# A third of 104 tiles fetched row by row, part of it by ScalarE, in a graph kernel paced by gathers

## The chip, the cores and the metric

The kernel runs on one core of a Trainium2 chip. The metric is device time in microseconds for one execution, the median of the runs; each comparison uses runs on the same chip.

## The reference

Two graph layers run on 12,500 nodes with 96 channels and 412,500 edges, sorted by destination. `src` and `dst` are the edges' ends.

```python
e = relu(edge_weight1 @ W_l0 + b_l0) @ W_l1 + b_l1
for l in (0, 1):                       # two convolutions: conv0, conv1
    msg = relu(h[src] + e)
    h = h + segment_sum(msg, dst)
    h = relu(relu(relu(h @ W_l_0 + b) @ W_l_1 + b))
x = layernorm(x + h)
# second layer ("last")
node_feat = batchnorm(relu(x @ W_node + b_node))
edge_feat = batchnorm(relu(edge_attr_4 @ W_edge + b_edge))
message = batchnorm(relu(concat(x[src], x[dst], edge_feat) @ W_msg + b_msg))
x = layernorm(x + segment_sum(message, dst) + node_feat)
```

## The kernel before

The edges are padded to 124 slabs of 26 tiles of 128 edges. `edge_pass` goes over all edges three times: conv0 (table `x_rows`), conv1 (`h1_rows`), last (`p_rows`). A pass has 31 iterations (`ITERS`) of four slabs (`V`), that is 104 tiles. A slab is cut into seven chunks of four tiles (the seventh has two), 28 chunks per iteration.

For each tile the source rows of its 128 edges, 384 bytes each, must be brought from the table in HBM into the slab's buffer `got[j]` (the profile calls them `early_got` for slabs 0 and 1 and `conv_got` or `last_got` for 2 and 3; `early_idx` holds the indices). POOL does it with one indirect DMA per tile (`gather`, line 289). Two of the 104 tiles are left out of POOL's list (`HAND`: tile 23 of slab 3 and of slab 2): SyncE brings them row by row in `fetch_rows`, 16 rows at a time. It reads 16 byte offsets from `hand_i` into registers (line 619) and issues one DMA of 384 bytes for each (line 623), 256 rows per iteration in shares by slab. Before a tile's rows may be written it waits until VectorE has added the rows of the iteration before (semaphore `add`). The offsets are made once, in conv0's preparation: two columns of the index input are loaded, turned on TensorE, multiplied by 384 on VectorE and stored in HBM (`hand_at`); SyncE loads 128 of them per tile and iteration (line 598).

A chunk's work is a chain over the engines. TensorE forms the hidden layer (line 636) and in conv1 also the edge features (642); ScalarE applies the relus (649, 655); in conv1 VectorE takes the features' statistics (721); TensorE multiplies (`ps_pre`, 1359); VectorE adds the gathered rows (734); ScalarE writes the message's first bf16 part (675); VectorE subtracts it (682), ScalarE casts the second part (688), VectorE makes the third (693); TensorE sums by destination with a one-hot matrix (699). Two banks of `ps_pre` alternate. `staged` writes the order out by hand: in step q each engine runs its plan's stages on chunk q minus the stage's lag. ScalarE's order in a step is: relu of chunk q, relu of the features of q, second part of q-2, message of q-1, then at the end of a slab loads for later slabs (582, 591, 286). VectorE's is: third part of q-3, one-hot and subtraction of q-2, statistics of q, addition of q-1. From iteration 8 on in conv0 and conv1, the stages of a node layer are set beside the steps of these plans, two rounds per iteration.

POOL waits in two ways. Ahead of each chunk it waits until the buffer's rows of the iteration before were added. And in `close` it waits at the first tile of a chunk for TensorE's segment sum of the fifth chunk before, and at the third tile for the product of the second chunk before; in conv0 this holds from iteration 6 on, in the other passes throughout.

In conv0 slabs 0 and 1 of iteration 0 are gathered during the preparation. Conv0 also splits the edge attributes in pieces: `load_piece` and `store_parts` are SyncE's, at the start and the end of an iteration.

Of the kernel before, what the change touches and what calls it, by code (L numbers as in the profile page):

```python
# [66 lines left out]
def hand_rows(tiles, j):  # L67

    return [(HAND[h], h, lo, hi) for h in range(tiles) for at, lo, hi in HAND[h][2] if at == j]

# [99 lines left out]
def gnn_kernel(nc, a, out):  # L170
# [22 lines left out]
    with ctx:  # L193
# [32 lines left out]
        fits = sb("fits", [1, 1], I32)  # L226
        hand_i = [sb(f"hand_i{h}", [1, P], I32) for h in range(len(HAND))]
# [34 lines left out]
        hand_at = nc.dram_tensor("hand_at", (len(HAND), ITERS * P), I32, kind="Internal").ap()  # L262
# [11 lines left out]
        early["handin"] = nc.alloc_semaphore("early_handin")  # L274
# [40 lines left out]
        class Preparation:  # L315


            def __init__(self, where):
# [14 lines left out]
                self.hand_c = [sb(f"hand_c{h}", [P, ITERS], I32, where) for h in range(len(HAND))]  # L333
                self.hand_f = [sb(f"hand_f{h}", [P, ITERS], F32, where) for h in range(len(HAND))]
                self.hand_n = [sb(f"hand_n{h}", [ITERS, P], I32, where) for h in range(len(HAND))]
# [25 lines left out]
            def load_hand_nodes(self, sp):  # L361
                for n, (slab, t, _) in zip(self.hand_c, HAND):
                    src = a["src_t"].rearrange("(k v) p t -> v t p k", v=V)[slab, t].unsqueeze(2)
                    sp.dma_start(n[:].unsqueeze(2), src, allow_slow_non_contiguous=True).then_inc(early["handin"], 16)

            def hand_numbers(self, v, sem):
                v.wait_ge(early["handin"], 16 * len(HAND))
                for n, f in zip(self.hand_c, self.hand_f):
                    v.tensor_copy(f[:], n[:]).then_inc(sem, 1)

            def turn_hand_nodes(self, pe, numbers, ident_in, sem, banks):
                pe.wait_ge(ident_in, 16)
                pe.wait_ge(numbers, len(HAND))
                for f, bank in zip(self.hand_f, banks):
                    pe.transpose(bank, f[:], ident[:]).then_inc(sem, 1)

            def hand_places(self, v, turned, sem, banks):
                v.wait_ge(turned, len(HAND))
                for n, bank in zip(self.hand_n, banks):
                    v.tensor_scalar(n[:], bank, float(4 * C), None, ALU.mult).then_inc(sem, 1)  # L380

# [4 lines left out]
            def load_cols(self, act, s):  # L386
                act.wait_ge(s["set_dst"], 16)
                act.wait_ge(s["set_near"], 16 * len(self.near_halves))
                act.dma_start(sums[0:C, :], a["x_cols"]).then_inc(early["cols"], 16)

            def products(self, pe, s, base_bank, count_bank, hand_banks):
# [5 lines left out]
                self.turn_hand_nodes(pe, s["hand_f"], s["ident"], s["hand_t"], hand_banks)  # L397

            def windows(self, v, s, base_bank, count_bank):
# [58 lines left out]
                go(v.memset(sums[C:C + 2, :], 1.0))  # L458
# [4 lines left out]
        def edge_pass(name, table, y=None, split_edges=False, stats=False, last=False):  # L463
# [12 lines left out]
            with ExitStack() as st:  # L476
# [79 lines left out]
                if split_edges:  # L556
                    base_bank, count_bank = ps["e"][0][:, 0:S], ps["e"][0][:, S:S + 4]
                    hand_banks = [ps["e"][0][0:ITERS, 4 + (h + 1) * P:4 + (h + 2) * P] for h in range(len(HAND))]
# [8 lines left out]
                NEAR = 6  # L567

                def left(k, q):

                    return Q * k + q - 1

# [27 lines left out]
                def store_hand_places(sp):  # L600
                    sp.wait_ge(s["hand_made"], len(HAND))
                    for h, n in enumerate(prep.hand_n):
                        sp.dma_start(hand_at[h:h + 1, :].rearrange("o (k p) -> (o k) p", p=P), n[:]).then_inc(s["hand_kept"], 16)
                    for x in (h1_all, p_all):
                        sp.dma_start(x[NPAD:NPAD + 1, :], ones[0:1, 0:C]).then_inc(s["hand_kept"], 16)
                    sp.wait_ge(s["hand_kept"], 16 * (len(HAND) + 2))

                def fetch_rows(sp, k, j, final):

                    for (slab, t, _), h, lo, hi in hand_rows(HANDS, j):  # L610
                        sp.wait_ge(s[f"hand_idx{h}"], 16 * (k + 1))
                        sp.nop(nofuse=True)
                        if not opening(k):
                            sp.wait_ge(s["add"], Q * (k - 1) + NC_ * slab + t // CH + 1)
                        sp.nop(nofuse=True)
                        to = got[slab][:].bitcast(U8)
                        for at in range(lo, hi, BATCH):
                            end = min(at + BATCH, hi)
                            _, places = nc.values_load_multi_w_load_instructions(
                                hand_i[h][0:1, at:end], engines=(mybir.EngineType.SP,), min_val=0, max_val=4 * C * (NPAD - 1),  # L620
                                skip_runtime_bounds_check_because="src names rows of the table, and the padding its last one")
                            for p, place in zip(range(at, end), places):
                                sp.dma_start(to[p:p + 1, 4 * t * C:4 * t * C + ROW_B],
                                             bytes_of[bass.ds(place, ROW_B)].unsqueeze(0)).then_inc(s[f"hand{h}"], 16)
                        if hi == P and not final:
# [117 lines left out]
                def prepare(v):  # L743
                    if not split_edges:
# [24 lines left out]
                    if split_edges:  # L769
                        go, done = chain(v, s["wcut"])  # L770
                        for i in range(2):
                            for c, (bank, at) in enumerate(cuts):
                                v.wait_ge(s["wx"], c + 1)
                                v.wait_ge(s[f"wp{i}"], c + 1)
                                v.tensor_tensor(bank, bank, w_p[i][:, at], ALU.subtract).then_inc(s[f"wrest{i}"], 1)
                        prep.hand_numbers(v, s["hand_f"])
# [15 lines left out]
                        prep.hand_places(v, s["hand_t"], s["hand_made"], hand_banks)  # L792
                        v.wait_ge(s["const"], 16 * (len(consts) - 1))
# [3 lines left out]
                        v.wait_ge(s["cols"], 16)  # L797
# [447 lines left out]
                def sync_windows(sp):  # L1245
                    if split_edges:
                        store_hand_places(sp)
                    for h in range(HANDS):
                        load_hand(sp, h, 0)
# [12 lines left out]
                    if split_edges:  # L1262
# [3 lines left out]
                        sp.wait_ge(s["eout"], 48 * ITERS)  # L1266

# [35 lines left out]
                def gpsimd_windows(gp):  # L1303
                    def close(k, q, i):


                        if i == 0:
                            sem, count = "seg", Q * k + q - 4 - (6 if opening(k) else 0)
                        elif i == 2:
                            sem, count = "pre", Q * k + q - 1 - (4 if opening(k) else 0)  # L1310
                        else:
                            return
                        if not opening(k) or count > 0:
                            gp.wait_ge(s[sem], count)
                            gp.nop(nofuse=True)

                    def body(k, near=False):
                        for j in range(V):
                            for g, (_, end) in enumerate(GROUPS):
# [7 lines left out]
                                for i, t in enumerate(pool_tiles(HANDS, j, g)):  # L1327
                                    if near:
                                        close(k, NC_ * j + g, i)
                                    gather(gp, table, got[j], idx[j], t, s[f"got{j}{g}"])  # L1330
                    body(0, near=not split_edges)
                    if split_edges:
                        with gp.Fori(1, NEAR) as k:
                            body(k)
                    with gp.Fori(NEAR if split_edges else 1, ITERS) as k:
                        body(k, near=True)
# [713 lines left out]
```

## Time and profile before

| | us |
|---|---|
| median of 2 runs | 12,002.9 |
| lowest, highest | 11,993.37, 12,012.42 |
| profiled execution, its own time | 11,993.72 |
| its span, first to last instruction | 11,991.9 |

The profile is of one execution, so durations and counts are held against 11,993.72. Busy time counts work on the engines; the issue of a DMA, a register read and a semaphore wait stand under the sequencer of the engine (ACTq, SPq). "Idle before" is the engine's idle time ahead of an instruction, with what ended it; "issue" means that nothing shown ended it.

### The profile page before, as it was taken

The numbers are of one execution on the slowest core, as the hardware profiler recorded it, in microseconds if no ns is written. First come the engines' busy times: TensorE is split into PE (matmuls) and PEld (weight loads), VectorE is DVE, ScalarE is ACT, GpSimd is POOL, SyncE is SP. The second block draws the span as 40 slices with busy tenths as digits, with TensorE's granted clock in tenths as the row PEclk, the third lists the DMA queues.
The fourth block names the chain that finished last, engine by engine and source line by source line (L and its number), as shares of the span: only waits on it lengthen the run. The fifth ranks groups of instructions, "written<-read, shape, count | busy, mean of one in ns | idle before, by whom it ended". The sixth has DMA issues, their size and how long they took to land. (4 is left out here: it accounts for less than half of the span.)

```text
span 11991.9 us, 212456 instructions
## 1 busy us (share of the span) xinstructions
PE 9507.6 (79%) x34166; PEld 6792.5 (57%) x34166; DVE 7503.8 (63%) x15608; ACT 4927.0 (41%) x11021; POOL 8981.4 (75%) x9539
## 2 busy tenths in 40 slices
PE   5877777777777888899999999977777777777777
PEld 4655555555555555566666666655555555555555
DVE  5544444444444555666666666667777777777777
ACT  3333333333333344444444444444444444444444
POOL 7777777777777777777777777767777777777776
PEclk9999999999999655555555555555555555555555
DMA  4222222222222222222222222222222222222222
GB/s 97 49 49 48 51 49 49 50 49 49 50 49 49 67 52 52 52 58 56 57 58 56 57 57 57 57 52 53 53 54 55 54 54 54 54 55 54 55 54 56
DMA packets 631635, 653.35 MB, mean 54 GB/s; under 512 B 464056, under 2 KB 464785, under 8 KB 629842
## 3 DMA queue, kind: packets, MB, share of 16 engines
q0 software_dynamic: 303552, 466.86, 18.7%
q10 hardware_dynamic: 171912, 128.24, 4.3%
q1 hardware_dynamic: 155014, 48.38, 1.9%
q14 instruction: 1110, 9.09, 0.3%
q8 instruction: 47, 0.77, 0.0%
HBM read 604.81 MB, written 39.47 MB: 54 GB/s over the span
## 5 line engine op out<-in xcount | busy, mean ns | idle before, releaser
L1359 PE MATMUL ps_pre<-w_e,conv_hid 97*128 97x96 f32 x12896 | 3270.3, 433 | 1058.4 <-DVE conv_part L693 1044.7
L1359 PEld LDWEIGHTS ps_pre<-w_e,conv_hid 97*128 97x128 f32 x12896 | 2874.9, 327 | 1798.2 <-issue 1283.6
L1359 PE MATMUL ps_pre<-last_w_q,last_hid 128*128 128x96 f32 x6448 | 1627.0, 432 | 1042.5 <-issue 783.5
L1359 PEld LDWEIGHTS ps_pre<-last_w_q,last_hid 128*128 128x128 f32 x6448 | 1440.1, 327 | 1430.7 <-issue 1285.9
L675 ACT ACTIVATE conv_part<-ps_pre 128x384 bf16<-128x384 f32 x1736 | 815.9, 470 | 3259.6 <-DVE ps_pre L734 3249.6
L289 POOL DMA_INDIRECT early_got<-p_rows,early_idx x1612 | 1521.7, 944 | 521.3 <-issue 447.7
L289 POOL DMA_INDIRECT early_got<-h_rows,early_idx x1612 | 1526.1, 947 | 513.2 <-issue 457.2
L699 PE MATMUL ps_win<-conv_part,conv_hot 128*112 128x288 bf16 x6448 | 1905.1, 446 | 1.5 <-DVE conv_part L693 1.3
L289 POOL DMA_INDIRECT early_got<-in_x_rows,early_idx x1612 | 1524.2, 946 | 496.2 <-issue 447.2
L289 POOL DMA_INDIRECT last_got<-p_rows,early_idx x1550 | 1463.7, 944 | 472.7 <-issue 421.8
L289 POOL DMA_INDIRECT conv_got<-h_rows,early_idx x1550 | 1462.7, 944 | 472.7 <-issue 425.1
L289 POOL DMA_INDIRECT conv_got<-in_x_rows,early_idx x1550 | 1462.4, 943 | 472.7 <-issue 422.0
L734 DVE TENSOR_TENSOR ps_pre<-ps_pre,early_got 128x384 f32<-128x384 f32 x1302 | 698.0, 536 | 1528.7 <-DMA early_got<-in_x_rows,early_idx 628.7
L649 ACT ACTIVATE conv_hid<-ps_hid 96x512 f32<-96x512 f32 x1736 | 971.9, 560 | 966.5 <-PE ps_hid L636 632.5
L699 PEld LDWEIGHTS ps_win<-conv_part,conv_hot 128*112 128x112 bf16 x6448 | 1292.3, 215 | 79.0 <-DVE conv_part L693 3.4
L734 DVE TENSOR_TENSOR ps_pre<-ps_pre,conv_got 128x384 f32<-128x384 f32 x868 | 465.9, 537 | 1325.0 <-DMA conv_got<-in_x_rows,early_idx 780.3
L636 PE MATMUL ps_hid<-conv_row,w_hid 12*96 12x512 bf16 x1736 | 1085.8, 625 | 60.1 <-DMA conv_row<-w_parts 53.2
L1504 DVE TENSOR_TENSOR conv_hot<-ps_own,rel 128x448 bf16<-128x448 f32 x1736 | 1013.3, 584 | 41.2 <-PE ps_win L699 27.6
L688 ACT CAST conv_part<-ps_pre 128x384 bf16<-128x384 f32 x1736 | 790.1, 455 | 491.4 <-DVE ps_pre L682 473.1
L699 PE MATMUL ps_win<-last_part,last_hot 128*112 128x291 bf16 x3224 | 964.0, 450 | 1.0 <-DVE last_part L693 0.9
L721 DVE BATCH_NORM_STATS2 conv_parts<-conv_feat 96x6 f32<-96x512 f32 x868 | 564.9, 651 | 629.5 <-ACT conv_feat L655 620.4
L693 DVE TENSOR_TENSOR conv_part<-ps_pre,conv_part 128x384 bf16<-128x384 f32 x1736 | 905.2, 521 | 60.7 <-issue 53.0
(260 smaller groups left out, 10566.3 us busy)
## 6 DMA issues: line engine op xcount, KB each, us to landing
conv_got<-in_x_rows SPq DMA_DIRECT2D x7936, 0.4 KB
conv_got<-h_rows SPq DMA_DIRECT2D x7936, 0.4 KB
last_got<-p_rows SPq DMA_DIRECT2D x7936, 0.4 KB
conv_row<-ea_parts ACTq DMA_DIRECT2D x372, 84.5 KB
last_row<-ea_parts ACTq DMA_DIRECT2D x372, 84.5 KB
early_got<-in_x_rows,early_idx POOLq DMA_INDIRECT x1612
early_got<-h_rows,early_idx POOLq DMA_INDIRECT x1612, 2.5
early_got<-p_rows,early_idx POOLq DMA_INDIRECT x1612
```

The lines of the kernel that those rows point to most:

```text
L289: gp.indirect_dma_start(to[:, t * C:(t + 1) * C], None, table, bass.IndirectOffsetOnAxis(index[:, t:t + 1], 0)).then_inc(sem, 16)
L636: pe.matmul(ps["hid"][0][0:HC, 0:nt * P], w_hid[:], row[r][AT:AT + K, t0 * P:(t0 + nt) * P], start=True, stop=True).then_inc(s["hid"], 1)
L649: act.activation(hid[b][0:C, 0:nt * P], ps["hid"][0][0:C, 0:nt * P], ACT.Relu).then_inc(s["rhid"], 1)
L675: act.activation(part_of(q, 0, nt)[:, :, 0:C], m3, ACT.Relu).then_inc(s["part0"], 1)
L688: act.copy(part_of(q, 1, nt)[:, :, 0:C], tiles_of(ps["pre"][b], nt, C)).then_inc(s["part1"], 1)
L693: v.tensor_tensor(part_of(q, 2, nt)[:, :, 0:C], tiles_of(ps["pre"][b], nt, C), part_of(q, 1, nt)[:, :, 0:C], ALU.subtract).then_inc(s["par ...
L699: return pe.matmul(bank[0:W, 0:3 * M].rearrange("p (i c) -> p i c", i=3), hot_b[:, t * W:(t + 1) * W], parts, start=start, stop=stop)
L721: v.bn_stats(parts[:, c * 6:(c + 1) * 6], feat[b][:, 0:nt * P]).then_inc(s["bn"], 1)
L734: v.tensor_tensor(at, at, got[j][:, t0 * C:(t0 + nt) * C], ALU.add).then_inc(s["add"], 1)
L1359: mm = pe.matmul(ps["pre"][q % 2][:, t * C:(t + 1) * C], hid[q % 2][0:P if last else C1, t * P:(t + 1) * P], w_q[j % U][:, c * C:(c + 1) * ...
L1504: v.tensor_tensor(hot[q % 2][:, 0:nt * W].rearrange("p (t w) -> p t w", w=W), iota[:, 0:W].unsqueeze(1).to_broadcast([P, nt, W]), rel[:, b ...
```

## The change

- Three tiles are taken from POOL in conv0 and conv1: tile 15 of slab 2 joins (chunk 17 of 28). The last pass keeps two.
- SyncE brings rows 0 to 27 of the third tile, ahead of its other rows of an iteration, and reads 32 numbers at a time instead of 16. ScalarE brings the other 100: four rows in each of 25 steps (18 to 27 for the next iteration, 0 to 14 of the same), behind the message and the loads, ahead of the next step's relus. Before every fifth of these it reads 20 offsets into registers; at step 18 it waits for the new offsets first. In iteration 0 SyncE brings 40 of these rows.
- The offsets no longer come from `hand_at`. Per tile and iteration SyncE loads 128 numbers straight from the index input (one column, 4 bytes each), and VectorE multiplies them by 384 right after the tile's addition. The transposes, the table and its loads go.
- POOL no longer waits for TensorE (`close` is gone).
- In conv0's preparation the cutting of the weights moves ahead, the load of the node columns moves behind ScalarE's stores, and the memset of two rows of `sums` becomes two DMAs. VectorE's last iteration is written out.

```diff
-BATCH = 16
-HAND = [(V - 1, 23, ((1, 0, 32), (2, 32, 96), (3, 96, P))), (2, 23, ((0, 0, 64), (1, 64, P)))]
-HAND_OF = {"conv0": 2, "conv1": 2, "last": 2}
+BATCH = 32
+HAND = [(V - 1, 23, ((1, 0, 32), (2, 32, 96), (3, 96, P))), (2, 23, ((0, 0, 64), (1, 64, P))), (2, 15, ())]
+HAND_OF = {"conv0": 3, "conv1": 3, "last": 2}
+ACT_LO = 28
+ACT_AHEAD, ACT_UNTIL, ACT_AT_ONCE, ACT_BATCH = 18, 15, 4, 20
...
+def hand_rows(tiles, j, first):
+    rows = [(h, lo, hi) for h in range(tiles) for at, lo, hi in HAND[h][2] if at == j]
+    if tiles == len(HAND) and j == 0:
+        rows.insert(0, (tiles - 1, 0, ACT_LO + (ACT_AT_ONCE * (NC_ * V - ACT_AHEAD) if first else 0)))
+    return rows
+
+def act_rows(q):
+    turns = [*range(ACT_AHEAD, Q), *range(ACT_UNTIL)]
+    if q not in turns:
+        return range(0)
+    lo = ACT_LO + ACT_AT_ONCE * turns.index(q)
+    return range(lo, lo + ACT_AT_ONCE)
...
                 def load_hand(sp, h, k):
-                    sp.dma_start(hand_i[h][:], hand_at[h:h + 1, bass.ds(k * P, P)]).then_inc(s[f"hand_idx{h}"], 16)
+                    slab, t, _ = HAND[h]
+                    numbers = a["src_t"].rearrange("(k v) p t -> v t k p", v=V)[slab, t]
+                    sp.dma_start(hand_n[h][:].unsqueeze(2), numbers[bass.ds(k, 1), :].unsqueeze(2),
+                                 allow_slow_non_contiguous=True).then_inc(s[f"hand_idx{h}"], 16)
+
+                def hand_places(v, h, k):
+                    v.wait_ge(s[f"hand_idx{h}"], 16 * (k + 1))
+                    v.tensor_scalar(hand_i[h][:], hand_n[h][:], float(4 * C), None, ALU.mult).then_inc(s[f"place{h}"], 1)
+
+                def place_rows(eng, h, rows, places):
+                    slab, t, _ = HAND[h]
+                    to = got[slab][:].bitcast(U8)
+                    for p in rows:
+                        eng.dma_start(to[p:p + 1, 4 * t * C:4 * t * C + ROW_B],
+                                      bytes_of[bass.ds(places[p], ROW_B)].unsqueeze(0)).then_inc(s[f"hand{h}"], 16)
...
+                def wait_place(eng, h, k):
+                    slab, t, _ = HAND[h]
+                    eng.wait_ge(s[f"place{h}"], k + 1)
+                    eng.nop(nofuse=True)
+                    if not opening(k):
+                        eng.wait_ge(s["add"], Q * (k - 1) + NC_ * slab + t // CH + 1)
+                    eng.nop(nofuse=True)
...
-                    def close(k, q, i):
-                        if i == 0:
-                            sem, count = "seg", Q * k + q - 4 - (6 if opening(k) else 0)
-                        elif i == 2:
-                            sem, count = "pre", Q * k + q - 1 - (4 if opening(k) else 0)
...
+                    def bring_rows(k, q):
+                        rows = act_rows(q)
+                        if not rows:
+                            return
+                        h = len(HAND) - 1
+                        if q == ACT_AHEAD or (q == 0 and opening(k)):
+                            wait_place(act, h, k)
+                        if (rows[0] - ACT_LO) % ACT_BATCH == 0:
+                            act_places.update(read_places(mybir.EngineType.Activation, h, rows[0], rows[0] + ACT_BATCH))
+                        place_rows(act, h, rows, act_places)
...
                     plan += [(2, lambda k, q: second_part(act, q, q % 2, Q * k + q)), (1, message), (1, next_rows), (2, next_idx)]
+                    if HANDS == len(HAND):
+                        plan += [(0, next_singles)]
...
                         add_gathered(v, j, q, q % 2, Q * k + q)
+                        if not closing(k):
+                            for h in here:
+                                hand_places(v, h, k + 1)
```

## Rows read from the trace of the kernel before

**Rows 1.** The page, totals by engine: busy us, share of the span, instructions.

```profile
PE 9507.6 (79%) x34166; PEld 6792.5 (57%) x34166; DVE 7503.8 (63%) x15608; ACT 4927.0 (41%) x11021; POOL 8981.4 (75%) x9539
```

**Rows 2.** Windows, one ms of each pass: length, then busy us (x instructions) by engine, clock, DMA share.

```profile
1000.00:2000.00 1000.00, 768.91 (x2796) 561.47 (x2794) 472.08 (x998) 328.43 (x713) 755.70 (x802) 1.00 0.23 49
5000.00:6000.00 1000.00, 915.50 (x3157) 631.83 (x3157) 639.81 (x1426) 446.89 (x986) 756.12 (x800) 0.50 0.26 57
8000.00:9000.00 1000.00, 741.41 (x2747) 539.27 (x2748) 769.01 (x1474) 478.44 (x1120) 751.00 (x796) 0.50 0.25 53
```

**Rows 3.** Groups on POOL, 200 to 760 us, then 1,000 to 2,000: count, busy, mean ns, idle before.

```profile
L289 POOL DMA_INDIRECT conv_got<-in_x_rows,early_idx x241 | 227.4, 943 | 73.5 <-issue 72.0 <-DVE ps_pre L734 1.5
...
L289 POOL DMA_INDIRECT conv_got<-in_x_rows,early_idx x386 | 364.2, 943 | 117.7 <-issue 103.7 <-PE ps_win L699 6.4 <-PE ps_pre L1359 6.4
```

**Rows 4.** Windows of VectorE's line 734 alone, the addition of gathered rows: busy us (x count).

```profile
221.20:669.90 448.70, 59.92 (x112) 1.00 0.24 49
2055.20:2564.60 509.40, 60.26 (x113) 1.00 0.23 49
4008.10:4111.20 103.10, 14.36 (x28) 0.50 0.23 51
5131.00:7685.20 2554.20, 298.99 (x561) 0.50 0.26 57
```

**Rows 5.** Waits of VectorE, conv1 from 5,130 to 7,685 us: us in total, times, longest.

```profile
DVE conv_parts L721 <- ACT conv_feat L655: 447.8, 373, 1.9
...
DVE ps_pre L734 <- DMA conv_got<-h_rows,early_idx: 122.5, 100, 2.6
DVE ps_pre L734 <- DMA early_got<-h_rows,early_idx: 77.3, 86, 1.8
```

**Rows 6.** Waits of POOL for TensorE, whole span.

```profile
POOL early_got L289 <- PE ps_pre L1359: 88.7, 270, 4.3
POOL early_got L289 <- PE ps_win L699: 74.7, 234, 2.5
```

**Rows 7.** Timeline of SyncE's queue in conv1: start, us, line, what, count.

```profile
5037.30 37.81 SPq L623 DMA_DIRECT2D conv_got<-h_rows  x96
5075.16 0.24 SPq L598 DMA_DIRECT2D hand_i<-hand_at  x1
5094.81 35.17 SPq L623 DMA_DIRECT2D conv_got<-h_rows  x79
```

**Rows 8.** Line 619, SyncE's read of 16 numbers: duration ns min/median/max.

```profile
L619 SPq TENSOR_LOAD <-hand_i x1488: 1130/1228/1492, 99.9 to 11869.1; - x186
```

**Rows 9.** Timeline of all engines, first iteration of conv1: start, us, what, [idle before].

```profile
4048.82 9.16 SPq L623 DMA_DIRECT2D conv_got<-h_rows  x25
...
4049.15 0.57 DVE L734 TENSOR_TENSOR ps_pre<-ps_pre,early_got 128x384 f32<-128x384 f32 x1 [0.70 <-PE ps_pre L1359]
...
4052.81 0.57 DVE L734 TENSOR_TENSOR ps_pre<-ps_pre,early_got 128x384 f32<-128x384 f32 x1 [0.51 <-PE ps_pre L1359]
...
4053.41 0.49 ACT L675 ACTIVATE conv_part<-ps_pre 128x384 bf16<-128x384 f32 x1 [1.72 <-DVE ps_pre L734]
...
4054.28 0.59 ACT L649 ACTIVATE conv_hid<-ps_hid 96x512 f32<-96x512 f32 x1 [0.39 <-PE ps_hid L636]
...
4055.50 0.69 DVE L721 BATCH_NORM_STATS2 conv_parts<-conv_feat 96x6 f32<-96x512 f32 x1 [0.66 <-ACT conv_feat L655]
...
4056.11 0.35 DVE L734 TENSOR_TENSOR ps_pre<-ps_pre,early_got 128x192 f32<-128x192 f32 x1
...
4056.54 0.96 ACTq L582 DMA_DIRECT2D conv_row<-w_parts  x3
```

**Rows 10.** Timeline of ScalarE, same iteration: three loads of the features' rows.

```profile
4064.86 1.21 ACTq L591 DMA_DIRECT2D conv_row<-ea_parts  x3
```

**Rows 11.** Line 1409, ScalarE's read of 7 numbers in the last pass: ns min/median/max.

```profile
L1409 ACTq TENSOR_LOAD <-head_i x124: 1140/1734/1887, 7987.3 to 11873.1; - x124
```

**Rows 12.** Waits of ScalarE, conv1 from 5,130 to 7,685 us.

```profile
ACT conv_part L675 <- DVE ps_pre L734: 853.4, 555, 3.4
```

More of the change, by code:

```diff
@@ L226, in gnn_kernel @@
         fits = sb("fits", [1, 1], I32)
+        hand_n = [sb(f"hand_n{h}", [1, P], I32) for h in range(len(HAND))]
         hand_i = [sb(f"hand_i{h}", [1, P], I32) for h in range(len(HAND))]
@@ new lines, in place_rows, with read_places @@
+                def place_rows(eng, h, rows, places):
[4 more added lines that the diff above has]
+                                      bytes_of[bass.ds(places[p], ROW_B)].unsqueeze(0)).then_inc(s[f"hand{h}"], 16)
+                def read_places(engine, h, lo, hi):
+                    _, places = nc.values_load_multi_w_load_instructions(
+                        hand_i[h][0:1, lo:hi], engines=(engine,), min_val=0, max_val=4 * C * (NPAD - 1),
+                        skip_runtime_bounds_check_because="src names rows of the table, and the padding its last one")
+                    return dict(zip(range(lo, hi), places))
@@ L617, in fetch_rows @@
                         for at in range(lo, hi, BATCH):
                             end = min(at + BATCH, hi)
[L619 to L624, printed above, removed]
@@ L625, in fetch_rows @@
-                        if hi == P and not final:
+                            place_rows(sp, h, range(at, end), read_places(mybir.EngineType.SP, h, at, end))
+                        if last_share(j, h) and not final:
                             load_hand(sp, h, k + 1)
@@ L743, in prepare @@
                 def prepare(v):
+                    if split_edges:
+                        go, done = chain(v, s["wcut"])
+                        for i in range(2):
+                            for c, (bank, at) in enumerate(cuts):
+                                v.wait_ge(s["wx"], c + 1)
+                                v.wait_ge(s[f"wp{i}"], c + 1)
+                                v.tensor_tensor(bank, bank, w_p[i][:, at], ALU.subtract).then_inc(s[f"wrest{i}"], 1)
                     if not split_edges:
@@ L1246, in sync_windows @@
                     if split_edges:
[L1247 to L1249 removed]
+                        for x in (h1_all, p_all):
+                            sp.dma_start(x[NPAD:NPAD + 1, :], ones[0:1, 0:C]).then_inc(s["rim"], 16)
+                    else:
+                        for h in range(HANDS):
+                            load_hand(sp, h, 0)
                     def body(k, late, final=False):
@@ L1326, in body @@
                                     continue
-                                for i, t in enumerate(pool_tiles(HANDS, j, g)):
-                                    if near:
-                                        close(k, NC_ * j + g, i)
+                                for t in pool_tiles(HANDS, j, g):
                                     gather(gp, table, got[j], idx[j], t, s[f"got{j}{g}"])
[L1331 to L1336, printed above, removed]
+                    repeat(gp, ITERS, body)
                 def tensor_windows(pe):
@@ L1537, in vector_windows @@
                         plan += [(0, add_constants), (2, lambda k, q: add_squares(v, q, q % 2, Q * k + q))]
+                    if not split_edges:
+                        for h in range(HANDS):
+                            hand_places(v, h, 0)
                     staged(v, ITERS, Q, plan, ahead=(lambda k: split_piece(v, k)) if split_edges else None,
-                           start=START, side=node_stages(v))
+                           start=START, side=node_stages(v), final=True)
                 NW = TILES
@@ L1712, in _ @@
                         prep.loads(sp, s)
+                        for h in range(HANDS):
+                            load_hand(sp, h, 0)
                         sp.dma_start(w_f[:], a["w_nat"].rearrange("o p i -> (o p) i")).then_inc(s["wf"], 16)
@@ L1783, in _ @@
                         prep.windows(v, s, base_bank, count_bank)
+                        for h in range(HANDS):
+                            hand_places(v, h, 0)
                     prepare(v)
```

99 lines of the change are left out of this document (29 added, 70 removed).

## The prediction

> **Terms.** A pass handles 31 iterations of 4 slabs of 26 tiles, so 104 tiles in 28 chunks per iteration; a "step" is one chunk. The passes are conv0, conv1 and last, about a third of the span each.
>
> **What bounds the kernel now.** I read first the totals [rows 1]: TensorE shows the most busy time, 79%, and POOL 75%. Totals don't name a bound, so I went to three equal stretches, one in each pass [rows 2]. Busy time of TensorE goes 769, 916, 741 us per ms and that of VectorE 472, 640, 769, with the work of each pass; only POOL's count stands still: 802, 800 and 796 gathers. Grouped by operation [rows 3], a gather takes 0.943 us and has 73.5/241 = 0.305 us of "issue" ahead of it, which is no wait but POOL's own gap, so POOL's pitch is 1.248 us and it never rests. 102 gathers x 1.248 = 127.3 us per iteration, x 31 x 3 = 11,838 us of the span of 11,992; the remaining 154 us are start, two changes of pass and the finish.
>
> Does the compute chain follow close behind? The additions of gathered rows (one per step) tell [rows 4]. Early in conv0, where POOL is ahead, 112 of them, four iterations, take 448.7 us: the chain's own pace there is 112 us per iteration. Steady conv0: 113 in 509.4, 127 per iteration, POOL's pace. Conv1's first iteration, again with POOL ahead: 28 in 103.1. Late conv1, where the node stages run beside: 561 in 2,554, or 127.5. How much of that is spare? There VectorE waited 122.5 + 77.3 = 200 us for gathers in 20 iterations [rows 5], so only 10 us per iteration; the chain alone would need some 117.5. TensorE's 916 us per ms (117 per iteration) say the same. Conv0 has 15 us spare or more, early conv1 some 24, late conv1 10.
>
> **Part 1, the third tile.** Tile 15 of slab 2 leaves POOL's list in conv0 and conv1: 31 x 2 gathers x 1.248 = **-77.4 us**, as long as nothing else sets the pace. POOL's iteration becomes 126.1 us.
>
> **Part 2, POOL's waits for TensorE.** In conv0's iterations 1 to 5 these waits were absent, and the gap was 0.305 us; later, with them, 117.7/386 = 0.305 [rows 3]. So a satisfied wait costs nothing. What stalls they caused is bounded by the waits on TensorE [rows 6]: the two groups with any stall above 0.3 us give 88.7 + 74.7 - 504 x 0.304 = 10 us. The price lies between 0 and -10 us; I take 0, nearest to the 0.305 pair. What they no longer do is stop POOL when the chain falls behind for some steps.
>
> **Part 3, SyncE.** It brings 28 more rows, 284 instead of 256. 96 rows, with five reads of numbers between them, took 37.81 us [rows 7]; with a read at 1.228 us [rows 8], a row alone is (37.81 - 6.14)/96 = 0.33. 28 rows cost 9.2 us; reading 32 at a time makes nine reads of 16, 8.6 us saved. Net zero, and SyncE idles from 5075.4 to 5094.8 in that iteration, 19 us [rows 7]. The extra rows stand first in the turn and wait for the addition of chunk 17; behind them are the rows of the second tile, which wait for chunk 19 anyway. Hidden; with that cover gone, 9 us per iteration. Each of its three loads of numbers per iteration now gathers 128 single numbers: one issue, today 0.24 [rows 7], of ScalarE's loads up to 0.40 [rows 10]: at most 1 us per iteration more, in the same idle time.
>
> **Part 4, VectorE.** Three multiplications of 128 numbers on one partition per iteration. The nearest row is the addition over 192 numbers on all partitions, 0.35 us [rows 9]: up to 1 us per iteration, hardly under half of it, against 10 us spare; I take 0. Each waits for a load that was issued after the tile's last row of the turn before; queued behind is VectorE's next step, and ScalarE's and SyncE's rows wait for it. That load has most of an iteration's lead for the third tile.
>
> **Part 5, ScalarE**, the part that can hurt. In 25 of 28 steps it issues four rows right behind the message activation and ahead of the next step's two relus; five times per iteration a read of 20 numbers precedes them. A row's issue: three loads of ScalarE take 0.96 us, 0.32 each [rows 9], much like SyncE's row; the long end is three in 1.21, 0.40 each [rows 10]. So four rows are 1.28 us (to 1.6), a read 1.23 (SyncE's [rows 8]) to 1.73 (ScalarE's, in the last pass [rows 11]), together 38 to 49 us per iteration of ScalarE's own sequence. Its idle time before the message, waiting for the addition, is 853.4 us in 20 iterations, 43 each [rows 12], which is where the rows fall; but they delay what stands behind them.
>
> Take the step at 4053 [rows 9]. The message starts at 4053.41, the first relu at 4054.28; the second relu and the statistics on VectorE (4055.50 to 4056.19) hang on it, and right behind them runs the next addition, at 4056.11. With 1.28 us of rows from 4053.46 on, the relu can't start before 4054.8, and the addition moves by 0.5 us. The step before shows where it's free: there the addition waited 0.51 us for TensorE. So an ordinary step of four tiles loses nothing; three of seven steps in a slab do: the one into the two-tile chunk 0.5; the one that already has 0.96 us of loads, about 0.6; the one with 1.21 us of loads, about 1.4. Four slabs: 10 us, less 1.5 for the three steps without rows. The five reads add 1.2 us each, 6. That's an estimate of 14.5 us per iteration of conv1, 132 in its late part when added to 117.5. Against it: after a late step TensorE already has the hidden products done, and the next can be as short as the 3.66 us from 4049.15 to 4052.81 [rows 9], where POOL's four gathers take 4.99; an estimated third to half is made up, and POOL, no longer held, keeps its lead. That leaves 125 to 132, and I take **127.5**, unchanged from now. In early conv1 the chain has 103 + 14.5 = 118, under 126.1: there POOL still sets the pace. In conv0 the statistics and the second relu are absent; ScalarE's rows meet no user before the next step, and the chain has 112 plus little. POOL sets the pace.
>
> Here a rule of the Trainium skill speaks against the change. What the rows show: while ScalarE issued three loads in 0.96 us, SyncE issued 25 rows and a read in 9.16 us [rows 9], its usual pitch; neither slowed the other. Perfetto Trace Analysis, section "DMA Instruction — HWDGE (DVE, Sync)", says that the block that makes the descriptors is locked for one sequencer's exclusive use, so a second issuer waits inside its issue time. By that rule alone a row on ScalarE could wait for one of SyncE's; what that would make of the time is rival (c).
>
> **Part 6, preparation and pass changes.** The transposes of numbers go, a long memset becomes a DMA, loads move. POOL gathers two slabs beside the preparation and the chain makes up 15 us per iteration, so a start some microseconds earlier or later is absorbed: 0. At the changes of pass POOL waits for the chain's tail, as now: 0.
>
> **Sum**, against the profiled execution's own 11,993.7 us: conv0 31 x -1.248 = -38.7; conv1's first nine iterations -11.2; its other 22 at 127.5, 0; everything else 0. That's -50, so 11,944. The median of the two runs, 12,002.9, lies 9 us above the profiled one, and the two differ by 19; I give the forecast as **11,945 us**, 0.5% under that median.
>
> **Rivals.**
> (a) POOL sets the pace everywhere and its few stalls go too: -77 - 10, **11,905**. For it: 43 us of idle on ScalarE against 38 of new issue. Against: the addition's spare in late conv1 is 10 us, not 43.
> (b) Slower: ScalarE's chain becomes the bound in late conv1, nothing is made up: 132 instead of 127.5, 22 x 4.5 = +99 - 50 = +49, **12,045**. It decides from the point where the rows cost the chain more than its 10 us of spare; above 1.28 us for four rows every further 0.1 us adds about 2.5 us per iteration, some 55 us in all. For it: VectorE already waits 447.8 us for the second relu in that stretch [rows 5]. Against: those steps are partly hidden by gathers.
> (c) The rows of the two issuers wait for each other: every row on ScalarE waits for an issue of SyncE's, 0.24 us [rows 7], 24 us per iteration, so late conv1 at about 151.5 and early at 142: 22 x 24 + 9 x 15 - 39 = +624, **12,620**. Against: the 9.16 us row.
> (d) The third tile lands late, so that VectorE waits for it instead of for a gather and nothing is won: **12,000**. Its last rows go out at step 14 and are needed at 17, three steps or 13 us later; against a row's issue of 0.32 us that's ample.
>
> **How the numbers follow.** Forecast 0.55; (a) 0.17; (b) 0.20; (c) 0.04; (d) 0.04. The range leaves out (c) and the upper part of (b): 11,900 to 12,070. A measurement of this kernel can tell about 2% (240 us) from no change: faster by more than that needs more than POOL gives, 0.01; slower is (c) and an upper tail of (b) with reads at 1.73 us and rows at 0.40, 0.05; within 0.94.
>
> **What the new profile would show.** 9,424 gathers at a gap of 0.305 us; 101 gathers, 126.1 us, per iteration in conv0. In late conv1, the waits of VectorE for gathers shrink from 10 us per iteration towards zero, and its waits for the second relu grow. I'm wrong if conv0's iteration isn't 126, if a row on ScalarE costs far from 0.32 us, or if late conv1's iteration lies outside 126 to 132.

## The result and the profile after

The changed kernel takes **12,266.5 us** (12,262.97 and 12,270.07) against 12,002.9: the ratio is **1.0227, 95% interval 1.0211 to 1.0244**. Forecast were 11,945 us and a range to 12,070. The change made the kernel slower by some 270 us, in one pass, by a mechanism that the prediction names, at a size it did not expect.

Where the time went is read from the starts of the additions (one per step, 28 per iteration; line 741 after, line 734 before). From conv0's first addition to conv1's: 3,902 us before, 3,872 after, and the first comes 7 us earlier. From conv1's first to the last pass's: 3,996 before, **4,309** after. From there to the end: 3,989 and 3,983. So 38 us are won up to conv1, 313 lost in conv1, and some 6 won behind it.

The page's totals after, as in [rows 1], and POOL's groups from 1,000 to 2,000 us, as in [rows 3] (count, busy, mean ns, idle before):

```profile
PE 9547.4 (78%) x34164; PEld 6788.5 (55%) x34164; DVE 7484.6 (61%) x15851; ACT 4873.5 (40%) x11021; POOL 8920.9 (73%) x9477
```

```profile
L307 POOL DMA_INDIRECT early_got<-in_x_rows,early_idx x416 | 392.5, 943 | 126.9 <-issue 123.0 <-DVE ps_pre L741 4.0
L307 POOL DMA_INDIRECT conv_got<-in_x_rows,early_idx x385 | 363.3, 944 | 117.6 <-issue 114.5 <-DVE ps_pre L741 3.1
```

POOL's work fell by 62 instructions, its pitch stayed (0.943 + 126.9/416 = 1.248 us). The totals show no new bound. The windows of the addition show it, as in [rows 4] (us, busy x count, clock, DMA share, GB/s): four iterations of early conv0, ten of steady conv0, four of early conv1, sixteen of late conv1.

```profile
334.30:823.10 488.80, 60.27 (x112) 1.00 0.24 49
2288.80:3549.90 1261.10, 150.67 (x280) 1.00 0.24 50
4231.60:4743.60 512.00, 58.49 (x112) 0.50 0.25 53
5554.80:7810.80 2256.00, 234.30 (x448) 0.50 0.24 52
```

Per iteration that's 122.2, 126.1, 128.0 and **141.0**; before, early conv0 had 112 and late conv1 127.5 [rows 4]. TensorE's granted clock is 1.00 (2.4 GHz) and then 0.50 (1.2 GHz) in the same passes as before [rows 4], so it is not what changed. Late conv1 is where the loss lies: 13.4 us in each of some 21 iterations, 281 of the 313; most of the rest is conv1's first iteration, 134 us after 106.7.

What ends VectorE's waits in late conv1, 20 iterations from 5,131 to 7,952 us, to be held against [rows 5] (us, times, longest):

```profile
DVE conv_parts L728 <- ACT conv_feat L662: 1056.0, 501, 4.4
...
DVE ps_pre L741 <- PE ps_pre L1347: 51.3, 78, 0.7
```

The waits for gathers are gone from the list. VectorE waits 53 us per iteration for ScalarE's second relu, where it was 22. One step of late conv1 that carries three loads beside its rows: ScalarE, its queue (ACTq) and VectorE's two instructions in the loop (start, us, what, idle before):

```profile
5842.66 0.49 ACT L682 ACTIVATE conv_part<-ps_pre 128x384 bf16<-128x384 f32 x1 [0.93 <-DVE ps_pre L741]
...
5842.74 1.22 ACTq L607 DMA_DIRECT2D conv_got<-h_rows  x4
...
5844.10 1.19 ACTq L586 DMA_DIRECT2D conv_row<-ea_parts  x3
...
5845.45 0.59 ACT L656 ACTIVATE conv_hid<-ps_hid 96x512 f32<-96x512 f32 x1 [2.29 <-issue]
...
5845.94 0.58 ACT L662 ACTIVATE conv_feat<-ps_feat 96x512 f32<-96x512 f32 x1
...
5846.56 0.69 DVE L728 BATCH_NORM_STATS2 conv_parts<-conv_feat 96x6 f32<-96x512 f32 x1 [1.41 <-ACT conv_feat L662]
...
5847.17 0.54 DVE L741 TENSOR_TENSOR ps_pre<-ps_pre,early_got 128x384 f32<-128x384 f32 x1
...
5847.75 0.49 ACT L682 ACTIVATE conv_part<-ps_pre 128x384 bf16<-128x384 f32 x1 [0.85 <-DVE ps_pre L741]
```

Read it as a ring: the message starts, behind it four rows, behind these three loads, then the two relus, the statistics, the addition, and the next message. The rows go out 0.08 us after the message starts, and from there on each starts about when the one above it ends. So in such a step most of the rows' 1.22 us is added to the step: it takes 5.18 us here and 4.02 in the run rows_ahead below, where the rows stand elsewhere (means of 16 iterations). Steps with rows alone are shorter; five of them take 3.83 to 4.08.

The prices of the new instructions (ns min/median/max): the reads of numbers, line 612, and ScalarE's rows in conv1, line 607.

```profile
L612 SPq TENSOR_LOAD <-hand_i x810: 562/2112/2339, 52.7 to 12130.0; - x162
L612 ACTq TENSOR_LOAD <-hand_i x306: 1424/1437/1801, 94.6 to 8133.0; - x153
...
L607 ACTq MOVE conv_got<-h_rows x3060: 29/29/38, 3966.1 to 8153.8; - x192
L607 ACTq DMA_DIRECT2D conv_got<-h_rows x3060: 234/235/557, 3966.2 to 8153.9; - x192
```

A row on ScalarE has a median pitch of 0.324 us and a read of 20 numbers takes 1.437, both as estimated (0.32; 1.23 to 1.73). But SyncE's read of 32 takes 2.11 us, not the 1.23 of 16.

### The profile page after: what moved, and what is told of

It reads as the page before. It is cut to its first block and busy times, and to the rows that moved or that the text cites. A ratio compares the mean times of both kernels' runs of the same rounds, so it can differ in the third digit from the quotient of the medians.

```text
span 12261.2 us, 221564 instructions
## 1 busy us (share of the span) xinstructions
PE 9547.4 (78%) x34164; PEld 6788.5 (55%) x34164; DVE 7484.6 (61%) x15851; ACT 4873.5 (40%) x11021; POOL 8920.9 (73%) x9477
## 5 line engine op out<-in xcount | busy, mean ns | idle before, releaser
L307 POOL DMA_INDIRECT conv_got<-h_rows,early_idx x1519 | 1434.8, 945 | 642.8 <-issue 625.8
L307 POOL DMA_INDIRECT conv_got<-in_x_rows,early_idx x1519 | 1433.3, 944 | 463.7 <-issue 455.8
L689 DVE SCALAR_TENSOR_TENSOR ps_pre<-ps_pre,conv_part 128x384 f32<-128x384 f32 x1736 | 912.4, 526 | 0.1
```

The costliest lines, as they stand in the source:

```text
L307: gp.indirect_dma_start(to[:, t * C:(t + 1) * C], None, table, bass.IndirectOffsetOnAxis(index[:, t:t + 1], 0)).then_inc(sem, 16)
L689: v.scalar_tensor_tensor(out=m3, in0=m3, scalar=0.0, in1=part_of(q, 0, nt)[:, :, 0:C], op0=ALU.max, op1=ALU.subtract).then_inc(s["rem"], 1)
```

## Experiments

**Theory T:** the loss is the issue time of ScalarE's rows and reads in conv1's ring of message, relus, statistics and addition. **Rivals:** POOL without its waits harms the chain (W); VectorE's multiplications or their loads hold it (V); the two queues hold each other up (L). The experiments' columns, from windows of the same stretches, are us per iteration.

| run | median us | ratio to before, 95% | conv0 early / steady | conv1 early / late |
|---|---|---|---|---|
| changed kernel | 12,266.5 | 1.0227 (1.0211–1.0244) | 122.2 / 126.1 | 128.0 / 141.0 |
| conv0_only | 11,942.7 | 0.9958 (0.9944–0.9972) | 122.9 / 126.1 | 127.3 / 127.4 |
| no_rows | 11,919.1 | 0.9937 (0.9922–0.9953) | 122.7 / 124.7 | 119.9 / 126.3 |
| rows_ahead | 11,906.0 | 0.9928 (0.9915–0.9942) | 122.2 / 126.1 | 120.0 / 126.5 |
| waits_back | 12,378.4 | 1.0322 (1.0306–1.0338) | 121.9 / 128.7 | 128.1 / 141.1 |
| fixed_places | 12,026.6 | 1.0026 (1.0016–1.0036) | 122.6 / 126.2 | 120.7 / 132.2 |
| rows_twice (1 run) | 13,239.0 | – | 122.5 / 126.1 | 162.2 / 172.8 |
| waits_no_sync | 12,326.4 | 1.0278 (1.0260–1.0295) | 113.2 / 128.5 | 128.4 / 141.1 |
| ahead_last | 11,870.5 | 0.9897 (0.9881–0.9914) | 122.2 / 126.1 | 120.6 / 126.5 |
| waits_off | 11,984.7 | 0.9993 (0.9984–1.0002) | 113.0 / 127.4 | 127.2 / 127.6 |
| two_rows | 11,967.2 | 0.9978 (0.9969–0.9987) | 122.3 / 124.3 | 119.2 / 128.9 |
| waits_no_rows | 12,033.8 | 1.0033 (1.0021–1.0045) | 122.7 / 126.1 | 126.2 / 126.2 |
| ahead_waits | 12,067.8 | 1.0063 (1.0048–1.0078) | 122.1 / 127.2 | 126.1 / 128.8 |

### Is it ScalarE's part? conv0_only and no_rows

```diff
-HAND_OF = {"conv0": 3, "conv1": 3, "last": 2}
+HAND_OF = {"conv0": 3, "conv1": 2, "last": 2}
```

> The third tile stays by single rows in conv0 alone; conv1 goes back to two tiles, keeping the new number loads, VectorE's multiplications and POOL without waits. Theory (T): the loss is the issue time of ScalarE's 100 rows and 5 reads of numbers in conv1, which lies in the loop message, two relus, statistics, addition, message; so conv1 returns to its 3,996 us and conv0 keeps its 38: 11,950 us, conv1's iteration 127.4. Rival (W): POOL without its waits for TensorE harms conv1's chain; then conv1's late iteration stays near 141, 12,230. Rival (V): the multiplications and the loads of single numbers hold VectorE; two of three remain, about two thirds of the 313 us, 12,160. Rival (L): the two queues' issues hold each other up; as T here, 11,950.

11,942.7, 7 us under T's number. Conv1 is back at 3,987 us with POOL unchecked and two of the three multiplications in place, so W and V are out as the cause of the 313 us. Conv0's 38 us stay won.

no_rows keeps the third tile off POOL's list in both passes (`ACT_EACH` is 0, `READS` false; in the first iteration SyncE brings `P - ACT_LO` rows more and ScalarE none):

```diff
-                        if (rows[0] - ACT_LO) % ACT_BATCH == 0:
+                        if READS and (rows[0] - ACT_LO) % ACT_BATCH == 0:
...
-                        place_rows(act, h, rows, act_places)
+                        place_rows(act, h, rows[:ACT_EACH], act_places)
...
-                v.wait_ge(s[f"hand{h}"], 16 * P * (k + 1))
+                v.wait_ge(s[f"hand{h}"], 16 * (P + (P if h < 2 else ACT_LO + 25 * ACT_EACH) * k))
```

> ScalarE issues neither rows nor reads; SyncE brings all 128 rows of the third tile in the first iteration, and from the second on 100 rows of that tile are left out (the old values stay), so the output is not the reference's. Waits, multiplications and number loads stay as in the changed kernel. T: POOL sets the pace of 126.1 us in both passes, conv1 takes 3,957 us instead of 4,309: 11,910. L: the same. W and V: ScalarE's part is not the cause, 12,200 or more.

11,919, 9 us over T's value, late conv1 at POOL's 126.3. ScalarE's rows and reads are the whole of conv1's loss.

### Amount or place? rows_ahead, fixed_places, rows_twice, two_rows

```diff
-    plan += [(2, lambda k, q: second_part(...)), (1, message), (1, next_rows), (2, next_idx)]
+    plan += [(2, lambda k, q: second_part(...))]
     if HANDS == len(HAND):
         plan += [(0, next_singles)]
+    plan += [(1, message), (1, next_rows), (2, next_idx)]
```

> ScalarE's rows and reads, same number, are issued ahead of the message activation instead of behind it, in the 0.85 to 1.1 us that it waits there for the addition. T: a step pays only what of 1.3 us stands over that wait, 0.2 to 0.45 us, and a read step 1.4 more; late conv1's iteration falls from 141 to 127 to 134, early to 126: 11,925 to 12,110. L, W, V: the place makes no difference, 12,265.

11,906, **0.9928 (0.9915 to 0.9942)**: with the same rows and reads on the same queue, standing ahead of the message instead of behind it, the kernel is faster than both, and faster than T's 11,925 to 12,110, which counted on the wait for the addition alone. L is out: it knows no place. So is the amount by itself, and so are the rows' transfers, which no_rows left out and which are all there. A step of the same stretch in this run:

```profile
5845.85 0.59 ACT L656 ACTIVATE conv_hid<-ps_hid 96x512 f32<-96x512 f32 x1 [0.39 <-issue]
...
5846.04 0.26 ACTq L607 DMA_DIRECT2D conv_got<-h_rows  x1
...
5846.35 0.58 ACT L662 ACTIVATE conv_feat<-ps_feat 96x512 f32<-96x512 f32 x1
...
5846.39 0.58 ACTq L607 DMA_DIRECT2D conv_got<-h_rows  x2
...
5846.82 0.48 ACT L695 CAST conv_part<-ps_pre 128x384 bf16<-128x384 f32 x1
...
5846.96 0.69 DVE L728 BATCH_NORM_STATS2 conv_parts<-conv_feat 96x6 f32<-96x512 f32 x1 [1.46 <-ACT conv_feat L662]
...
5847.05 0.23 ACTq L607 DMA_DIRECT2D conv_got<-h_rows  x1
...
5847.57 0.54 DVE L741 TENSOR_TENSOR ps_pre<-ps_pre,early_got 128x384 f32<-128x384 f32 x1
...
5848.23 0.49 ACT L682 ACTIVATE conv_part<-ps_pre 128x384 bf16<-128x384 f32 x1 [0.93 <-DVE ps_pre L741]
```

In program order the four rows stand behind both relus and the cast, yet the first goes out at 5846.04, while the first relu runs. ScalarE's queue had handed the three activations to the engine and went on; the rows are done at 5847.3, before the addition. Behind the message there is one activation to hide under instead of three. Worked out over all groups of rows from 5,700 to 7,500 us, 0.71 of 1.37 us lie under activations here, 0.27 of 1.36 in the changed kernel. The Trainium skill, page Advanced Engine Details and Errata, section "Sequencer and Instruction Queues", gives the loop behind this: the sequencer reads the next instruction and, if it is the engine's, pushes it into a queue, where it waits for its semaphores. The trace agrees, by these 0.71 us.

fixed_places:

```diff
-    if (rows[0] - ACT_LO) % ACT_BATCH == 0:
-        act_places.update(read_places(mybir.EngineType.Activation, h, rows[0], rows[0] + ACT_BATCH))
+    act_places.update({p: p * ROW_B for p in rows})
```

> ScalarE still issues its 100 rows per iteration behind the message, but reads no numbers: its rows come from fixed places of the table, so that part of the computation is another one. It prices the five reads of 20 numbers (1.437 us each on ScalarE in the changed kernel's trace, 7.2 us per iteration). T, all issue time lands in the loop: late conv1 141.0 - 7.2 = 133.8, early 127.8 - 7.2 = 120.6, in all 12,263 - 30 x 7.2 = 12,045. If the reads fall in idle time: 12,263. If the reads carry the loss (they stand in the steps that grew most, 1.5 to 3 us each): late conv1 back at 127 to 130, 11,920 to 11,980.

Late conv1 132.2, so the five reads cost 8.8 us per iteration, somewhat over their own 7.2; in all 12,027, where T gave 12,045. Without the reads alone, 7.2 of ScalarE's 39.6 us of issue per iteration, 240 of the 270 us come back.

rows_twice:

```diff
     place_rows(act, h, rows, act_places)
+    if stats:
+        place_rows(act, h, rows, act_places, twin)
...
-    v.wait_ge(s[f"hand{h}"], 16 * P * (k + 1))
+    v.wait_ge(s[f"hand{h}"], 16 * (P * (k + 1) + ((60 + 100 * k) if h == 2 and stats else 0)))
```

> In conv1 ScalarE issues each of its rows twice, the second time into a tile that nobody reads: 4 rows x 0.324 us = 1.30 us more in 25 steps, 32.4 us per iteration. T, all of it in the loop: late conv1 141.0 + 32.4 = 173.4, 13,265. If only the steps with loads pay, as the prediction reckoned (a third of the steps): late 141 + 11 to 15, 12,600 to 12,730.

Late conv1 172.8, 31.8 us more for 32.4 us more of issue; 13,239 in one run. From four rows on, nearly all of it lands. two_rows is no_rows with `ACT_EACH = 2` and the reads kept:

> ScalarE, behind the message as in the change, issues two rows per step instead of four, with the same five reads; SyncE brings all 128 rows in the first iteration of each pass, and from then on 50 rows of the third tile are left out. Theory M: ScalarE's and VectorE's loop is a second path beside the others, 100 us per iteration in late conv1 without rows (141.0 less 31.8 for 100 rows, as issuing them twice shows, less 8.8 for the reads, as leaving these out shows); the slower of that loop, POOL and TensorE sets the pace. Then 100 + 8.8 + 15.9 = 125, under POOL's 126.3: late conv1 at 126.3, 11,910 to 11,930. Rival: the rows add to the chain's 117.5 us, half of them 12 and the reads with them, 129 to 134: 11,980 to 12,090.

Late conv1 128.9, over M's 126.3 and just under the rival's 129; the 11,967 lie between the two ranges, so neither theory has it. From four rows to two 12.1 us go of the 16.2 that are taken out; M's straight line is too simple. The cost bends: nearly whole above four rows, three quarters of it between four and two. Below two no run tells, as POOL's 126.3 is near. The windows of late conv1 of these four, 16 iterations each (fixed_places, rows_twice, two_rows, rows_ahead):

```profile
5481.80:7596.70 2114.90, 235.00 (x448) 0.50 0.27 56
```

```profile
5938.80:8704.10 2765.30, 234.31 (x448) 0.50 0.20 42
```

```profile
5482.00:7544.00 2062.00, 235.98 (x448) 0.50 0.26 57
```

```profile
5464.50:7488.20 2023.70, 237.47 (x448) 0.50 0.26 58
```

### What are POOL's waits worth? waits_back, waits_off, waits_no_sync, waits_no_rows, ahead_waits

waits_back is the changed kernel with the `close` of before called ahead of the first and third gather of a chunk group again:

```diff
...
+    for i, t in enumerate(pool_tiles(HANDS, j, g)):
+        if near:
+            close(k, NC_ * j + g, i)
```

> The changed kernel with POOL's waits for TensorE put back as they were. T, L and V: 12,265 within 15 us, late conv1 at 141. W: conv1 recovers, 11,950 to 12,000.

12,378: **112 us slower** than the changed kernel, where no theory had it slower. Late conv1 stays at 141.1, so W is out again; 102 of the 112 are conv0's: 128.7 per iteration instead of 126.1 once the waits set in (its seventh iteration, as before). There POOL waits for TensorE, VectorE for ScalarE's copy of the edges' piece (ten iterations, 2,360 to 3,646 us):

```profile
POOL early_got L307 <- PE ps_pre L1369: 36.7, 36, 3.0
...
DVE conv_e_p L1306 <- ACT ps_e L1297: 47.2, 10, 4.8
```

waits_off is the kernel before with that call taken out:

> The kernel before, with nothing changed but POOL's waits for TensorE left out. Part 2 of the prediction alone: 0 to -10 us, 11,985 to 11,994; steady iterations 127.3 in conv0 and 127.5 in late conv1, as with the waits. Rival: the 2.5 us per iteration that the waits cost beside the third tile are there in the kernel before too, 25 iterations of conv0: 11,930.

11,984.7, ratio 0.9993 (0.9984 to 1.0002): in the kernel before the waits cost nothing that can be told.

waits_no_sync is waits_back with SyncE's share of the third tile left out:

```diff
-    rows.insert(0, (tiles - 1, 0, ACT_LO + (ACT_AT_ONCE * (NC_ * V - ACT_AHEAD) if first else 0)))
+    rows.insert(0, (tiles - 1, 0, ACT_LO + ACT_AT_ONCE * (NC_ * V - ACT_AHEAD) if first else 0))
```

> POOL's waits for TensorE put back, as in the run where they cost conv0 102 us, and SyncE's 28 rows of the third tile left out after the first iteration (the old values stay, the output is not the reference's). Theory S: SyncE's round of rows and of the edges' pieces sets conv0's early pace (112.4 before, 122 now; its queue is never idle there), it brings the pieces 4.9 us late to VectorE, the chain stops and POOL's waits pass that stop on. Then early conv0 returns to 112 to 113, steady conv0 to 126.1, and of the 12,375 some 100 us go: 12,275. Rival: it is ScalarE's rows that make the waits bite: conv0 stays at 121.7 early and 128.7 later, 12,375. Late conv1 is 141 by both.

Half of S holds. Early conv0 returns to 113.2, so SyncE's round set that pace, but steady conv0 stays at 128.5: it isn't SyncE that makes the waits bite. waits_no_rows is no_rows with the waits back:

> POOL's waits for TensorE back, and ScalarE issues neither rows nor reads (SyncE brings all 128 in the first iteration, 28 after that; 100 are left out). Theory A: ScalarE's rows stand ahead of its copy of the edges' piece at the start of an iteration in conv0, VectorE's split comes up to 4.9 us late, and POOL's waits pass the stop on. Then steady conv0 is at 124 to 126.1 as without the waits, and the run at 11,915 to 11,935. Rival: the third tile off POOL's list is enough for the waits to bite: steady conv0 128.5, 11,980 to 12,020.

Steady conv0 126.1, and VectorE's wait for the copied piece falls to 0.8 us per iteration (2,362 to 3,623 us):

```profile
DVE conv_e_p L1308 <- ACT ps_e L1299: 8.4, 10, 0.9
```

So A's place is shown: ScalarE's rows and reads are what delays the piece. Its total is missed by 100 us: with the waits, what the first iterations lose (139.6 us in conv0, 154.8 in conv1, much the same in no_rows) isn't made up. Early conv1 stays at 126.2 where no_rows has 119.9; conv0 takes 56 us more than in no_rows, conv1 43.

> The rows ahead of the message, with POOL's waits for TensorE back: is their removal worth anything to the faster version? By A the rows stand behind the relus and ahead of the message, no longer last before the copy of the piece, so the waits cost little: 11,906 to 11,940. Rival: conv0 again at 128.5 from the sixth iteration on, some 62 to 102 us more: 11,970 to 12,010.

12,068, the rival's side and past it: the waits cost the faster version 162 us, in conv0 (127.2), early conv1 (126.1 for 120.0) and late conv1 (128.8 for 126.5). In conv0 VectorE still waits up to 3.5 us for the copied piece, which A had not expected with the rows ahead. The reading that fits, though no run isolates it: with waits that follow the chain closely, each late step costs POOL time that it can't win back. Which step it is in late conv1 was not taken apart.

### The version that beats both: ahead_last

```diff
 (rows_ahead)
-HAND_OF = {"conv0": 3, "conv1": 3, "last": 2}
+HAND_OF = {"conv0": 3, "conv1": 3, "last": 3}
```

> Rows ahead of the message, and the third tile by single rows in the last pass as well. If ScalarE's and VectorE's work leaves the room there too, its iteration goes from 127.5 to 126.1 and the whole from 11,906 to 11,866. Against: ScalarE has seven more loads per slab and a square there and VectorE shows 769 us busy per ms; if its rows then set the pace, the last pass gets slower by 5 to 15 us per iteration: 12,060 to 12,370. I give the first six chances in ten.

**11,870.5 us, 0.9897 (0.9881 to 0.9914)**, some 124 us under the kernel before, with the last pass at 126.2 (16 iterations of the addition):

```profile
9410.50:11430.10 2019.60, 239.99 (x448) 0.50 0.27 55
```

## Why the prediction was wrong

**The step that failed is Part 5's term of 14.5 us per iteration, and the sentence behind it that a third to half is made up.** The prices were right (row 0.324, read 1.437 us); of the 25 x 1.30 + 5 x 1.44 = 39.6 us of issue the prediction let 14.5 land in the chain, 6 for the reads and 8.5 for the rows. In late conv1 23.5 landed, held against the prediction's 117.5 for the chain alone, an estimate that no run checks: 8.8 for the reads (fixed_places) and so some 14.7 for the rows. So nothing net was made up.

Where it lands can be read step by step in early conv1. Held against the first iteration of conv1 in the kernel before, where no gather or row holds the chain up, the iteration (the mean of the pass's third to sixth) takes 128.0 us for 106.7. The eleven steps with rows alone grew by 0.9 us together, so the prediction's "an ordinary step of four tiles loses nothing" held. The eight with loads beside the rows grew by 7.4 (two of them had no loads in that first iteration) and the five with a read by 10.9; the three without rows shrank by 1.0. The step at the turn of the iteration grew by 3.2, which isn't the rows' doing: it takes 6.6 us here and 6.3 in rows_ahead. That makes some 18 us for the 14.5, on a chain of some 110 instead of 103: the 28 additions in 103.1 us [rows 4], which the prediction took for an iteration, are only 27 steps from the first to the last.

The mechanism was rival (b)'s, at 141 instead of 132 late, and early conv1, which (b) left at POOL's 126.1, is over it as well. Moving the rows from behind the message and the loads to ahead of them, which the prediction didn't weigh, was worth 360 us.

**Part 1** held: steady conv0 at 126.1, up to conv1's first addition 38 us for the 38.7 forecast, and POOL's gathers of conv0 span 3,913 us, where they spanned 3,953 before; where ScalarE's rows don't bind (rows_ahead), conv1 takes 3,954, 42 less.

**Part 2** held for the kernel before (waits_off, 8 us, within 0 to -10). Its 0 doesn't hold for the changed one: there POOL's waits are not satisfied in time, and their removal is worth 112 us, by waits_back.

**Part 3**, net zero for SyncE, was wrong without harm. A read of 32 takes 2.11 us, 1.7 reads of 16; nine of them are 19 us for the 19.7 that sixteen took, so the 8.6 us saved aren't there. And the 112 us that the prediction called the chain's own pace in early conv0 are SyncE's round. Its queue in one such iteration, before and after:

```profile
320.05 0.40 SPq L1273 DMA_DIRECT2D conv_e_f<-in_ea_nat  x1
322.01 65.23 SPq L623 DMA_DIRECT2D conv_got<-in_x_rows  x160
...
389.06 37.63 SPq L623 DMA_DIRECT2D conv_got<-in_x_rows  x96
...
432.58 0.40 SPq L1273 DMA_DIRECT2D conv_e_f<-in_ea_nat  x1
```

```profile
322.45 0.41 SPq L1281 DMA_DIRECT2D conv_e_f<-in_ea_nat  x1
325.15 9.49 SPq L607 DMA_DIRECT2D conv_got<-in_x_rows  x28
...
337.92 61.55 SPq L607 DMA_DIRECT2D conv_got<-in_x_rows  x160
...
402.71 35.91 SPq L607 DMA_DIRECT2D conv_got<-in_x_rows  x96
...
444.90 0.41 SPq L1281 DMA_DIRECT2D conv_e_f<-in_ea_nat  x1
```

It went from 112.5 us (432.58 - 320.05) to 122.5 (444.90 - 322.45), and VectorE's wait for its rows, once per iteration, from 9.8 us at most to 15.3. Conv0 has 3.6 us to spare under POOL's 126.1, not 14. The idle 19 us [rows 7] were late conv1's; in early conv1 the round is without a pause as well. With ScalarE's part left out (no_rows) it takes 119.5 us there, the iteration 119.9, and VectorE waits for its rows (the second line is cut by the window's end):

```profile
4266.70 62.51 SPq L609 DMA_DIRECT2D conv_got<-h_rows  x160
...
4386.17 13.93 SPq L609 DMA_DIRECT2D conv_got<-h_rows  x34
```

```profile
DVE ps_pre L743 <- DMA conv_got<-h_rows: 36.4, 4, 9.6
```

So SyncE, and not the chain, limits early conv1 where ScalarE's rows don't.

**Part 4** held: conv0_only keeps two multiplications in conv1 and its late iteration is 127.4. **Part 6** held at the change of pass: conv0's last iteration takes 169.9 us for 169.8. It left out conv1's first iteration, 134 us for 106.7, in which VectorE waits 12 us for SyncE's rows of the other two tiles, queued behind its 68 opening ones; that is made up only where the chain has spare (rows_ahead).

**Rivals.** (a) is what rows_ahead gives: 11,906 for 11,905, by another order of the queue. (c) is out: a row on ScalarE takes 0.251 us on average while SyncE issues within 0.4 us of it (4,916 rows) and 0.252 where it doesn't (1,204), so no wait for the other queue shows. The lock in the Trainium skill, Perfetto Trace Analysis, section "DMA Instruction — HWDGE (DVE, Sync)", lets one expect such a wait; the measurement shows none. (d) is out: the addition of the third tile's chunk waits for single rows nowhere in conv0 or conv1 by more than 0.2 us.

What stays open: why the reads cost 8.8 us for 7.2 of their own, why the rows cost more in late conv1 than in early, what the chain alone takes there, and where late conv1 loses 2.3 us to POOL's waits in ahead_waits.

## What to carry to other kernels

Work that is issued on an engine's queue is priced by its place in the ring of waits: draw the ring (who starts when who ends) and go through it step by step. Here four rows were nearly free in a step that carried nothing else, and cost about 0.9 us (7.4 over eight) where loads stood beside them; once the slack is used up, nearly all of the issue time lands, as rows_twice shows. Put DMA issues behind several instructions that are ready to run, not between an instruction that ends a wait and the one that everybody waits for next. And a wait that costs nothing today is priced for today's even steps only: before keeping or dropping it, ask what lead it takes away when another step comes late.

## What the runs showed of the hardware

Reads of numbers into registers took 1.23 us for 16, 1.44 for 20 and 2.11 for 32: 0.055 us per number on 0.35 us by these three. ScalarE's read of 7 numbers in the last pass, 1.73 us at the median [rows 11], doesn't lie on that line. ScalarE's queue issued rows at a pitch of 0.324 us while its engine ran up to three activations handed over before them. Two queues issuing at once, at 0.32 us per row each, didn't slow each other.
